# Causal masks of the maxima stage: four quarter-array tiles per slot in place of two full-array matmuls

## The edit

`hide` becomes a tensor of two planes. Plane 0 has the mask of a diagonal 64x64 block in the rows 0 to 63 and, again, in the rows 64 to 127, in its first 64 columns. Plane 1 has the masked value in its first 64 columns, and in its last 64 columns the same 64x64 mask in both halves of the rows. Each slot's mask is then added by four matmuls with a 64x64 block of the identity: rows 0 to 63 of the array serve the first bank, rows 64 to 127 the second; the first 64 columns write the output rows 0 to 63, 64 wide for each diagonal, the last 64 write the output rows 64 to 127, 128 wide. The products, their order, and all that follows stay.

```diff
-        hide = sb("hide", [P, P], BF16, c=c12)
+        hide = sb("hide", [P, 2, P], BF16, c=c12)
...
-                ch.inc(pool.memset(hide[:, :], 0.0))
+                ch.inc(pool.memset(hide[:, 0, :], 0.0))
+                ch.inc(pool.memset(hide[:, 1, 0:CHUNK], MASKED))
+                ch.inc(pool.memset(hide[:, 1, CHUNK:], 0.0))
...
-                for lo, base, step, channel, fill in ((0, 0, -1, 1, MASKED), (0, CHUNK - 1, 0, -1, MASKED),
-                                                      (CHUNK, -CHUNK, -1, 1, MASKED), (CHUNK, -CHUNK, 0, 1, 0.0)):
-                    chunk = hide[:, lo:lo + CHUNK]
-                    ch.inc(pool.affine_select(out=chunk, in_=chunk, compare_op=ALU.is_ge, fill=fill, base=base,
-                                              pattern=[[step, CHUNK]], channel_multiplier=channel))
-                    ch.wait(pool)
+                for upper in range(2):
+                    rows = slice(upper * CHUNK, (upper + 1) * CHUNK)
+                    for q in range(2):
+                        own = hide[rows, q, q * CHUNK:(q + 1) * CHUNK]
+                        ch.inc(pool.affine_select(out=own, in_=own, compare_op=ALU.is_ge, fill=MASKED, base=0,
+                                                  pattern=[[-1, CHUNK]], channel_multiplier=1))
+                        ch.wait(pool)
...
                 def masks(n, t):
                     s, bank = ORDER[t], slot_bank(n, t)
-                    for b in range(2):
-                        d = pm[:, bank + b, :].rearrange("p (n c) -> p n c", c=P)[:, diagonals(s), :]
-                        mm = pe.matmul(d, ident_bf[:, :], hide[:, :].unsqueeze(1).to_broadcast([P, 1 if s < 8 else 2, P]),
-                                       start=False, stop=True, skip_group_check=True)
+                    n_diagonal = 1 if s < 8 else 2
+                    for q, width in ((0, CHUNK), (1, P)):
+                        out = slice(q * CHUNK, (q + 1) * CHUNK)
+                        for b in range(2):
+                            rows = slice(b * CHUNK, (b + 1) * CHUNK)
+                            d = pm[out, bank + b, :].rearrange("p (n c) -> p n c", c=P)[:, diagonals(s), 0:width]
+                            mm = pe.matmul(d, ident_bf[rows, rows],
+                                           hide[rows, q, 0:width].unsqueeze(1).to_broadcast([CHUNK, n_diagonal, width]),
+                                           start=False, stop=True, skip_group_check=True)
                     mm.then_inc(b_s, 1)
```

## The program it belongs to

```python
scores = jnp.einsum('bqhd,bkhd->bhqk', q, k) * attn_scale[0]
mask = _chunk_mask(T, CHUNK)          # CHUNK = 64
scores = jnp.where(mask[None, None], -jnp.inf, scores)
attn = jax.nn.softmax(scores, axis=-1)
```

## Baseline

| | |
|---|---|
| median of three runs | 503.66 us (500.94 to 505.59) |
| the profiled execution | 500.97 us |
| its span | 499.1 us |
| TensorE busy in the span | 425.9 us (85%) |
| mean granted TensorE clock | 0.928 |
| mask matmuls (L1153) | 48.5 us busy, 320 of them |
| products (L1144) | 43.5 us busy, 512 of them |
| ScalarE copies (L1091) | 110.9 us busy, 45.1 us idle before them |
| VectorE reductions (L958) | 58.7 us busy, 44.9 us idle before them |

### Profiler output for the unedited kernel

The page is one execution under the profiler, slowest core; times in us unless marked ns, Lnnn a source line. Parts: engine busy times, 40 slices in busy tenths (PEclk is TensorE's granted clock), DMA queues, the critical chain, the costliest instruction groups (busy, mean ns, idle before and its releaser), DMA issues. The chain is left out here.

```text
span 499.1 us, 10164 instructions
## 1 busy us (share of the span) xinstructions
PE 425.9 (85%) x3350; PEld 223.4 (45%) x3350; DVE 354.9 (71%) x772; ACT 340.2 (68%) x406; POOL 246.3 (49%) x252
## 2 busy tenths in 40 slices
PE   2989598879797916799999939999999999999994
PEld 1566545344352503455565523444443434444442
DVE  5674875578797943978888845778777777677775
ACT  2465543767686723488887828887878887888780
POOL 6477000677777788800000037716547465665671
PEclk9989798988897965899999968999999999999998
DMA  6868467432488792225342001372747474756001
GB/s 189 307 217 263 113 201 246 122 96 77 73 164 146 148 154 51 70 77 148 114 113 78 16 22 37 78 165 46 170 107 153 100 153 95 147 111 128 24 2 42
DMA packets 45615, 59.41 MB, mean 119 GB/s; under 512 B 9530, under 2 KB 37644, under 8 KB 44412
## 3 DMA queue, kind: packets, MB, share of 16 engines
q1 hardware_dynamic: 40332, 56.08, 46.1%
q0 software_dynamic: 4096, 2.62, 2.6%
q10 hardware_dynamic: 1152, 0.26, 0.3%
HBM read 44.00 MB, written 20.71 MB: 130 GB/s over the span
## 5 line engine op out<-in xcount | busy, mean ns | idle before, releaser
L1425 ACT ACTIVATE pb<-ps 128x1024 f32<-128x1024 f32 x160 | 155.4, 1024 | 30.3 <-PE ps L1547 30.3
L1460 DVE TENSOR_TENSOR pb<-pb,keep_min 128x512 f32<-128x512 f32 (+1 forms) x160 | 105.3, 669 | 58.9 <-ACT pb L1425 58.4
L1091 ACT ACTIVATE cp<-pm 128x1024 bf16<-128x1024 f32 x112 | 110.9, 1022 | 45.1 <-PE pm L1153 39.6
L1547 PE MATMUL ps<-qT,kT 74*128 74x384 bf16 (+3 forms) x512 | 96.0, 308 | 3.7 <-ACTq L1415 2.1
L924 POOL DMA_INDIRECT xg_d<-xn_all,idx x64 | 65.8, 1028 | 60.4 <-issue 60.4
L958 DVE TENSOR_REDUCE blkmax<-pm 128x8 f32<-128x1024 f32 x48 | 58.7, 1222 | 44.9 <-PE pm L1153 44.6
L1565 PE MATMUL po<-pb,v_s 128*32 128x512 f32 (+3 forms) x1024 | 89.3, 445 | 0.7 <-DVE pb L1460 0.7
L1391 POOL DMA_INDIRECT g<-y_d,idx_s x64 | 70.5, 1102 | 23.9 <-issue 17.1
L1547 PEld LDWEIGHTS ps<-qT,kT 74*128 74x128 bf16 x512 | 37.8, 98 | 76.7 <-ACT pb L1425 47.5
L1144 PE MATMUL pm<-mk,mq 32*128 32x128 bf16 (+3 forms) x512 | 43.5, 315 | 19.3 <-DMA mk<-kp_d 9.1
L1153 PE MATMUL pm<-hide,ident_bf 128*128 128x256 bf16 (+1 forms) x320 | 48.5, 265 | 0.0
(11 more groups left out here) (142 smaller groups left out, 570.3 us busy)
## 6 DMA issues: line engine op xcount, KB each, us to landing
qT<-qp_d SPq DMA_DIRECT2D x24, 384.0 KB
kT<-kp_d SPq DMA_DIRECT2D x24, 384.0 KB
mq<-qp_d SPq DMA_DIRECT2D x64, 64.0 KB, 3.1
mk<-kp_d SPq DMA_DIRECT2D x64, 64.0 KB, 3.2
w_s<-in_L_ffn_W_dram SPq DMA_DIRECT2D x16, 256.0 KB, 3.2
qp_d<-parts SPq DMA_DIRECT2D x8, 384.0 KB, 2.8
kp_d<-parts SPq DMA_DIRECT2D x8, 384.0 KB, 3.4
xT<-xnT_d SPq DMA_DIRECT2D x12, 256.0 KB, 4.7
```

Of the source, the lines that this page charges most:

```text
L1091: act.activation(cp[:, y % NCP, :, :], pm[:, bank:bank + 2, :].rearrange("p a (b c) -> p (a b) c", c=P), ACT.Copy).then_inc(b_cp, 1)
L1425: act.activation(pb[:, r, :], ps[:, s:s + 2, :].rearrange("p a c -> p (a c)"), ACT.Exp).then_inc(a_e, 1)
L1460: dve.tensor_tensor(v, v, m, ALU.min).then_inc(a_m, 1)
L1547: mm = pe.matmul(o, kT[0:SROWS, k % 2, h, kt * P:(kt + 1) * P], qT[0:SROWS, k % 2, h, 0:nq], start=(c0 % 512 == 0), stop=True, skip_group_ ...
```

## Expected

TensorE, the busiest engine, was taken to bound the maxima stage: 14 us saved over eight batches, about 10 us in the six that count, about 4 us kept after added loads and handovers, giving 499.6 us, between 493 and 505.5.

## On the chip

New time over old: 1.011, so slower.

The changed kernel takes 507.15 us (median of 20 runs, 504.33 to 513.61), the kernel before, run beside it 20 times, 504.59 us (497.17 to 509.56). The ratio is 1.011, with an interval from 1.0081 to 1.014. That ratio leaves out runs more than 1.5% above the fastest of their kernel, which here takes away half the runs of the kernel before and one of the changed kernel; over all 20 runs each the medians differ by 0.5% and the means by 3.1 us. So the change made the kernel slower, by some 0.5 to 1%, where 4 us less were forecast.

A forecast was written before the change was run, and what follows sets the result against it.

The forecast's parts named there:

- if all four stream at once, the longest sets the time, and half of it goes: Masks in the maxima stage: one slot's four tiles overlap, saving about 1.8 us a batch, 14 us over eight batches.
- part of it back: Masks in the maxima stage: two more weight loads and matmuls per slot reduce the saving; no separate size given.
- under half of TensorE's saving reaches the end: Six batches of the maxima stage: of about 10 us, about 4 us kept, ScalarE and VectorE being close behind TensorE.
- a less busy TensorE running slower: Maxima stage, 128.5 to 150 us, clock 0.92: a less busy TensorE may also run slower; no size given.
- the wait for batch 4's loads: Maxima stage: batch 4 waited 9.1 us for its loads; what batches 2 and 3 save is lost there.
- The strongest way to the other side: Maxima-stage masks: no tile overlap or separate weight loads add 14 us, some 7 reaching the end, 510 us; no separate chance.

## Looking back

### Why the prediction was wrong

The forecast was 499.6 us, 4 us less; measured were 507.15 us against 504.59.

- **The main cause that nothing was gained is the change of tile shape.** The step that failed is "if all four stream at once, the longest sets the time, and half of it goes", about 1.8 us a batch, with the added weight loads taking "part of it back". The tiles do stream together: four full matmuls of 256 columns took 0.44 us, so 256 columns need 0.11 us, and the small tiles of a single slot hand over after 0.23 us, which serial streaming of their 768 columns (0.33 us) would not allow. But of these 0.23 us about 0.12 are not streaming, and the next piece's first weight load, which began 0.11 us ahead of its matmul before, now begins with it, so that the piece takes 0.10 us longer. For a single slot that is 0.23 plus 0.10 against 0.23; for a pair with two diagonals 0.34 plus 0.10 against 0.44. Part of what is added vanishes in waits for other engines (one of 0.90 us for the expert's input became 0.82). A batch of the expert half went from 22.30 to 22.41 us.
- The 0.12 us do not grow with the number of tiles: the four tiles of a single slot hand over after 0.23 us, the eight of a pair with one diagonal, which stream as long, after 0.23 to 0.24, and the eight of a pair with two diagonals, which stream 0.11 us longer, after 0.34. So they are paid once a turn, as a change of shape is, and not for each tile's weight load.
- The Trainium skill, "TensorEngine Tiling (Array Packing)", Key Properties, says that a change of the tiling mode drains TensorE, while a change of tile within a mode does not; the trace agrees with its 0.12 us. From the products to the end of the expert piece the old order changed shape once (32 rows to full, the masks and the piece being both full); the new order changes it twice.
- **That it is the small tiles and not the other engines was shown by a run** that kept the full array and streamed only half of each diagonal's columns (the rest of the mask left out): its masks handed over after 0.12 and 0.24 us, and a batch took 21.56 us, 0.74 less than before. The forecast's guess that under half of TensorE's saving reaches the end fits the expert half (0.74 of 1.8); there was only no saving to pass on.
- **The changed kernel was not only no faster but slower, by 3.1 us in the mean; this goes with the small tiles in the first slots of the fallback batches and with a lower granted clock of TensorE, on which the forecast had put no price.** It named a less busy TensorE running slower in half a sentence. The two levels are 1.2 and 2.4 GHz; after each batch edge of the fallback half the clock falls to 0.50, and in the first profile of the changed kernel it stays there longer: the first four batches had 0.88, 0.85 and 0.79 against 0.91, 0.92 and 0.85, and took 88.05 against 84.60 us. It is not so in every execution: in a second profile of the changed kernel they had 0.91, 0.85 and 0.92 and took 84.81 us. Over all runs the mean granted clock of the whole execution was 0.910 to 0.912 in the three sets that have small tiles in the first slots of the fallback batches (the changed kernel twice, 20 and 6 runs, and small tiles in batches 0 to 3 only, 12 runs), and 0.921 to 0.927 where the full array stands there (the kernel before, small tiles in batches 4 to 7 only, and the full array put back in the first 12 slots of batches 0 to 4); single runs scatter by about 0.007 around these means. With the full array back in those slots and small tiles everywhere else the kernel took 506.30 us, ratio 0.991 (0.986 to 0.996); the changed kernel, measured again, took 508.59, ratio 1.013 (1.007 to 1.019). So the runs show that small tiles in these slots lower the mean clock.
- **How the lower clock becomes a longer execution is not shown.** In the first pair of profiles the wait for batch 4's loads took up most of what the first four batches lost (43.51 us became 40.53), as the forecast expected of savings there, and the stage grew by only 0.6 us; with small tiles in batches 0 to 3 only, those batches took 86.77 us, and yet the stage took 203.4, no more than before. In the second profile of the changed kernel the stage took 209.0 us because the loads of batch 4 came 103 us after its first product and not 94 to 97; whether the change has a part in that was not tried.
- **The exact size of the loss stays open too.** The kernel before, measured against itself, came out 2.1 us apart in the mean, and the set-up and the attention vary between profiles by 4.8 and 6.0 us whatever the masks are. The loss of the changed kernel is 2.6 us by the medians and 3.0 to 3.1 by the means, both times it was measured; with small tiles in batches 0 to 3 alone it was 2.6 us by the medians and none by the ratio. Nor is it known which property of the small tiles, fewer columns or less of the array, lowers the clock: with half the columns in the full shape it was 0.917, in the mean of only four runs.
- The strongest way to the other side, that the tiles do not overlap or each pays its own weight load (510 us), was not what happened: the time ended on the other side, but for another reason.

### What to carry to other kernels

Before a short full-array matmul is split into small tiles, look at its neighbours: if the piece behind it is full-array, read in the trace how far ahead that piece's first weights are loaded; the split loses this and adds a wait at the change of shape, here 0.2 us a time, twice what halved streaming gave a single slot. Fewer columns in the same shape gave 0.74 us a batch (with part of the mask left out) where small tiles gave none. And compare the granted clock over all runs, not in one profile: it separated the kernels here more clearly than the times did.

### What the runs showed of the hardware

A turn with 64x64 tiles between products of 32 rows and a full-array piece spent about 0.12 us beyond the streaming, with four tiles as with eight, and the piece behind it took 0.10 us longer, as its first weight load no longer ran ahead. Quarter tiles in place of full-array matmuls in the first 12 slots of batches 0 to 4 (60 of 160 slots) went with a mean granted clock of the whole execution of 0.911 instead of 0.921. The same kernel reached the same first product at 88.76 us in one execution and at 93.56 us in another, and its attention took 206.7 and 210.6 us.
